# A chunked gated scan on TensorE: three blocks of small products per group in place of four, with the group's outputs formed one block later

**Profile.** The page is one execution under the profiler, slowest core; times in us unless marked ns, Lnnn a source line. Parts: engine busy times, 40 slices in busy tenths (PEclk is TensorE's granted clock), DMA queues, the critical chain, the costliest instruction groups (busy, mean ns, idle before and its releaser), DMA issues.

```text
span 1824.3 us, 45913 instructions; the slowest of 8 cores (1815.0 to 1824.3 us)
## 1 busy us (share of the span) xinstructions
PE 1754.0 (96%) x17221; PEld 1158.8 (64%) x17376; DVE 1223.9 (67%) x2008; ACT 921.2 (50%) x1768; POOL 92.1 (5%) x123
## 2 busy tenths in 40 slices
PE   3899999999999999999999999999999999999999
PEld 1566666666666666666666774848575766767584
DVE  2176756575788888888886547575757565666656
ACT  3446776767666676667675440615142332425160
POOL 1000000000011111111110000000000000000000
PEclk9999999999999999999999999999999999999999
DMA  9927646664586677775864632112131313030301
GB/s 177 173 88 199 164 128 167 181 160 131 146 187 162 183 171 185 160 186 168 175 161 133 224 122 82 59 43 97 41 99 35 105 36 105 30 110 24 115 2 64
DMA packets 208190, 227.11 MB, mean 124 GB/s; under 512 B 139204, under 2 KB 155748, under 8 KB 207080
## 3 DMA queue, kind: packets, MB, share of 16 engines
q1 hardware_dynamic: 196728, 196.37, 40.3%
q0 software_dynamic: 11248, 27.79, 6.8%
HBM read 157.01 MB, written 47.19 MB: 112 GB/s over the span
## 4 chain that ended last, share of the span: by engine, by line
PE 88%; DVE 4%; DMA 3%; issue 2%; ACT 1%; SPq 0%; DVEq 0%; ACTq 0%; POOLq 0%
PE pD L780 18%; PE pD L760 10%; PE pU L1046 8%; PE pU L1024 7%; PE pB L1046 6%; PE pB L1024 6%; PE pD L1046 5%; PE pD L1024 4%; PE pD L824 4%; PE pT L1046 3%; PE pT L1024 3%; DMA Kt<-IAKp 2%; PE pD L810 2%; PE pD L789 1%; DMA wgk_sb<-wgk 1%
## 5 line engine op out<-in xcount | busy, mean ns | idle before, releaser
L1113 ACT ACTIVATE e_scr<-pD 128x512 f32<-128x512 f32 x128 | 76.6, 599 | 125.4 <-PE pD L780 125.1
L1329 DVE TENSOR_TENSOR M_sb<-pU,consts_s 128x512 bf16<-128x512 f32 x128 | 82.4, 686 | 80.0 <-PE pU L882 79.9
L1230 ACT ACTIVATE cpx<-pU 128x512 f32<-128x512 f32 x38 | 22.7, 597 | 223.9 <-PE pU L1024 216.7
L780 PE MATMUL pD<-wgc_sb,xn_fm 128*128 128x512 bf16 x512 | 122.5, 382 | 5.9 <-ACT e_scr L1113 2.8
L780 PE MATMUL pD<-wgk_sb,xn_fm 128*128 128x512 bf16 x510 | 122.1, 382 | 2.3 <-issue 2.2
L760 PE MATMUL pD<-xn_fm,wq_sb 128*128 128x256 f16 x1024 | 119.9, 273 | 2.8 <-ACT Q_fm L1103 2.8
L780 PE MATMUL pD<-wv_sb,xn_fm 128*128 128x512 bf16 x467 | 116.8, 387 | 5.7 <-issue 4.2
L760 PE MATMUL pD<-xn_fm,wk_sb 128*128 128x256 f16 x1024 | 121.5, 275 | 0.0
L824 PE MATMUL pD<-wo_sb,attn 128*128 128x512 bf16 x478 | 113.4, 379 | 3.7 <-issue 2.9
L1046 PE MATMUL pB<-W2q,h_fm 128*128 128x512 fp8e4 x512 | 115.7, 379 | 0.0
L760 PEld LDWEIGHTS pD<-xn_fm,wk_sb 128*128 128x128 bf16 x1024 | 98.5, 99 | 17.8
(11 more groups left out here) (189 smaller groups left out, 3938.6 us busy)
## 6 DMA issues: line engine op xcount, KB each, us to landing
wstage<-w SPq DMA_DIRECT2D x96, 512.0 KB, 4.5
wstage<-w SPq DMA_DIRECT2D x64, 256.0 KB, 3.3
xB_sb<-x SPq DMA_DIRECT2D x32, 512.0 KB, 4.8
y<-xB_sb SPq DMA_DIRECT2D x32, 512.0 KB, 5.2
x_sb<-x SPq DMA_DIRECT2D x30, 512.0 KB, 5.0
ypart<-out_sb SPq DMA_DIRECT2D x32, 256.0 KB, 2.7
yp_sb<-ypart SPq DMA_DIRECT2D x32, 256.0 KB, 2.6
xnpart<-xn_fm SPq DMA_DIRECT2D x14, 512.0 KB, 5.7
```

What stands on the lines that cost most here:

```text
L780: mm = e.matmul(out[:, :], xn_fm[(cc // 2) % 2][:, at:at + 128], W[n][:, D * k + 512 * h:D * k + 512 * (h + 1)], start=(kind == "v" and k ...
L1113: e.activation(e_scr[:, 512 * h:512 * (h + 1)], src[:, :], AF.Exp, scale=-1.0).then_inc(s_ev, 1)
L1230: e.activation(cpx[n % 2][:, :], sets[n % 2][0][:, :], AF.Copy).then_inc(s_cpx, 1)
L1329: return e.tensor_tensor(four(dst, 128), four(src[:, :], 128), mask[:, None, :].to_broadcast([128, 4, 128]), ALU.mult)
```

**Starting point.**

- time, median of 3: 1823.35 us (1822.33 to 1823.38)
- profiled execution: time, span: 1825.93 us, 1824.3 us
- spans of the eight cores: 1815.0 to 1824.3 us
- granted TensorE clock: 0.995 to 0.998 of full speed
- busy: PE, PEld, DVE, ACT, POOL: 1754.0, 1158.8, 1223.9, 921.2, 92.1 us
- chain that ended last: PE 88%, DVE 4%, DMA 3%, issue 2%, ACT 1%
- 200 to 400 us: PE, DVE, ACT busy: 196.01, 127.58, 140.70 us
- 400 to 600 us: PE, DVE, ACT busy: 192.59, 152.61, 130.10 us

**Computes.**

```python
def step(carry, inp):                       # one token of the scan, 16 heads of 64
    S_K, C_QV, G = carry
    q_t, k_t, v_t, aK_t, aC_t = inp
    gate_outer = aK_t[..., :, None] * aK_t[..., None, :]
    C_QV_prev = aC_t[..., None] * C_QV
    k_t_C = einsum('bhk,bhkv->bhv', k_t, C_QV_prev)
    G = aK_t[..., None] * G + k_t[..., :, None] * k_t_C[..., None, :]
    S_K = gate_outer * S_K + k_t[..., :, None] * k_t[..., None, :]
    C_QV = C_QV_prev + q_t[..., :, None] * v_t[..., None, :]
    S_C = einsum('bhij,bhjv->bhiv', S_K, C_QV)
    return (S_K, C_QV, G), einsum('bhk,bhkv->bhv', q_t, S_C - G)

xn = layernorm(x)                           # x: (8, 4096, 1024)
# q, k, v = xn @ W; aK, aC = sigmoid(xn @ Wg + bg)
y = x + scan(q, k, v, aK, aC) @ W_o
y = y + gelu(xn @ ternary(W1).T + b1) @ ternary(W2).T + b2     # FF = 4096
```

**Modification.** A group now has three blocks. `scores(n)` is the old step_a. After one dense product comes `turn_over(n - 1)`: outputs of the group before (old step_d) interleaved with the key product of this group (old step_b), by form of tile, and then the state terms. `weights_of_values(n)` is the old step_c. So two gaps are full and one, between scores and `turn_over`, holds one dense product. The outputs take a dense bank ("o") in place of `pT`, U has two buffers, the state terms go to `pU` alone, and the attention outputs have three half-size buffers. The rounding of feed-forward weights is on ScalarE, and v of chunk 0 is formed ahead of the scan. Two feed-forward products follow the last group.

```diff
@@ gap_units
     if c % 2 == 0:
-        gaps = [gk, gc + cum[0][0:1], [v[0], cum[0][1]], [v[1], cum[1][0]], wo + cum[1][1:2],
-                q[0:2] + col, q[2:3], q[3:4]]
+        gaps = [gk, wo[0:1], [gc[0], ck[0]], [gc[1], ck[1]], [v[0], cc[0]], [v[1], wo[1], cc[1]] + col,
+                q[0:2], q[2:4]]
     else:
-        gaps = [gk, k[0:2], [cum[0][0], gc[0]], [gc[1], k[2], cum[0][1]], [k[3], cum[1][0]],
-                [v[0], cum[1][1]], [v[1], wo[0]] + col, wo[1:2]]
+        gaps = [gk, k[0:1], [gc[0], ck[0]], [gc[1], ck[1], k[1]], k[2:4], [cc[0], cc[1]] + col,
+                [v[0], wo[0]], [v[1], wo[1]]]
     if c == 0:
-        w = [("v", 0, 0), ("v", 0, 1)]
-        gaps = [[w[0], cum[0][0]], [w[1], cum[0][1]], [v[0], cum[1][0]], [v[1], cum[1][1]],
-                q[0:1], q[1:2] + col, q[2:3], q[3:4]]
+        gaps = [[v[0], ck[0]], [ck[1]], [cc[0], v[1]], [cc[1]], [], col, q[0:2], q[2:4]]
     elif c == 1:
+        gaps = [[k[0], ck[0]], [k[1]], [k[2], ck[1]], [k[3]], [v[0], cc[0]], [cc[1]] + col,
+                [v[1], wo[0]], [wo[1]]]
     elif c == 2:
+        gaps = [[v[0], ck[0]], [wo[0]], [ck[1], v[1]], [cc[0]], [wo[1], cc[1]], col, q[0:2], q[2:4]]
...
     if c == CH - 1:
-        return [ffn[5:7], ffn[7:9], ffn[9:11], ffn[11:13], ffn[13:15], ffn[15:16], wo[0:1], wo[1:2]]
+        return [ffn[4:6], ffn[6:7], ffn[7:9], ffn[9:10], ffn[10:12], ffn[12:13], wo + ffn[13:14], []]
+def last_units(CH):
+    return fill_units()[14:16] + [("wo", CH - 1, 0), ("wo", CH - 1, 1)]
@@ tensor_a
-                def step_a(c, g):
+                def scores(n):
...
-                        e.wait_ge(s_SC, n)
+                        e.wait_ge(s_Mm, n)
...
-                        e.wait_ge(s_Gst, n)
+                        e.wait_ge(s_Wn, n)
...
+                def turn_over(n):
+                    o = dense_bank(dense.at[("o", n)]) if n >= 0 else None
+                    if n >= 0:
+                        of_state(n, o)          # outputs: state x F, state x X   (quarter tiles)
+                    if n + 1 < NG:
+                        of_state_next(n + 1)    # first half of the old step_b    (quarter tiles)
+                    if n >= 0:
+                        of_values(n, o)         # outputs: V x M, W x U           (half tiles)
+                    if n + 1 < NG:
+                        of_keys(n + 1)          # K x U, becomes F                (half tiles)
+                    if n >= 0:
+                        state_terms(n)          # terms of the three states       (half tiles)
+                def weights_of_values(n):
                     e.wait_ge(s_F, n + 1)
+                    if n > 0:
+                        e.wait_ge(s_Gst, n)
+                        e.wait_ge(s_SC, n)
...
                     for s in range(8):
-                        (step_a, step_b, step_c, step_d)[s % 4](c, s // 4)
-                        for u in gaps[s]:
+                        n = 2 * c + s // 4
+                        if s % 4 == 0:
+                            scores(n)
+                        elif s % 4 == 2:
+                            weights_of_values(n)
+                        ahead = 1 if s % 4 == 0 else 0
+                        for u in gaps[s][:ahead]:
                             piece(u)
+                        if s % 4 == 0:
+                            turn_over(n - 1)
+                        for u in gaps[s][ahead:]:
+                            piece(u)
+                turn_over(NG - 1)
@@ scalar_a
+                def to_int(i):                  # taken from VectorE
+                    w = wstage[i % 2][:, :]
+                    e.wait_ge(q_ld[i % 2], loaded(i))
+                    e.activation(w, w, AF.Identity, scale=colst[:, i // 32:i // 32 + 1],
+                                 bias=cbias[:, 3:4]).then_inc(s_int, 1)
@@ vector_a, the loop over s
-                        (step_a, step_b, step_c, step_d)[s % 4](c, s // 4)
+                        if s % 4 == 0:
+                            step_a(c, s // 4)
+                            step_b(c, s // 4)
+                            if n > 0:
+                                step_d((n - 1) // 2, (n - 1) % 2)
```

More of the change, by code:

```diff
@@ L76, in gap_units @@
     if c == CH - 2:
-        return [[u for u in g if there(u)] for g in gaps[:5]] + [ffn[0:2] + col, ffn[2:3], ffn[3:5]]
+        return [[u for u in g if there(u)] for g in gaps[:6]] + [ffn[0:2], ffn[2:4]]
     if c == CH - 1:
-        return [ffn[5:7], ffn[7:9], ffn[9:11], ffn[11:13], ffn[13:15], ffn[15:16], wo[0:1], wo[1:2]]
+        return [ffn[4:6], ffn[6:7], ffn[7:9], ffn[9:10], ffn[10:12], ffn[12:13], wo + ffn[13:14], []]
     return [[u for u in g if there(u)] for g in gaps]
+def last_units(CH):
+    return fill_units()[14:16] + [("wo", CH - 1, 0), ("wo", CH - 1, 1)]
 def first_units():
@@ L105, in __init__ @@
         for c in range(CH):
-            for g in gap_units(c, CH):
-                self.order += g
-        self.order += [("wo", CH - 1, 0), ("wo", CH - 1, 1)]
+            for s, g in enumerate(gap_units(c, CH)):
+                ahead = 1 if s % 4 == 0 else 0
+                self.order += g[:ahead]
+                if s % 4 == 0 and 2 * c + s // 4 > 0:
+                    self.order.append(("o", 2 * c + s // 4 - 1))
+                self.order += g[ahead:]
+        self.order += [("o", 2 * CH - 1)] + last_units(CH)
         self.at = {u: i for i, u in enumerate(self.order)}
@@ L132, in sum_slots @@
     where = [(c, s) for c in range(CH)
-             for s in ((), (3, 5, 7), (1, 2, 3, 5, 6, 7))[min(c, 2)]]
-    where = [(c, s) for c, s in where if c % 6 < 5 or s not in (3, 5)]
+             for s in ((), (4, 5, 7), (0, 2, 4, 5, 6, 7))[min(c, 2)]]
     return {w: j for j, w in enumerate(where[:64])}
@@ L171, in sums_kept @@
         v = c - self.first - 1
-        return [(v, {3: 0, 5: 1}[s])] if 0 <= v < 16 and s in (3, 5) else []
+        return [(v, {4: 0, 7: 1}[s])] if 0 <= v < 16 and s in (4, 7) else []
 def build(T=4096):
@@ L315, in build @@
             Zt = [sbA("Zt%d" % i, [128, D], BF16) for i in range(2)]
-            U_sb = sbA("U_sb", [128, 2 * 512], BF16)
+            U_sb = [sbA("U_sb%d" % i, [128, 2 * 512], BF16) for i in range(2)]
             B_sb = sbA("B_sb", [128, 2 * 512], BF16)
@@ L326, in build @@
             ERst = [sbA("ERst%d" % i, [128, 8], F32) for i in range(2)]
-            attn = [sbA("attn%d" % i, [128, D], BF16) for i in range(2)]
+            attn = [sbA("attn%d" % i, [128, 512], BF16) for i in range(3)]
             out_sb = sbA("out_sb", [128, D], BF16)
@@ L563, in sync_a @@
                             store_xn(1)
-                        if c == CH - 3 and s in (2, 3, 4, 5):
-                            if s == 2:
+                        if c == CH - 3 and s in (4, 5, 6, 7):
+                            if s == 4:
                                 stored(4)
                                 e.wait_ge(s_dense, dense.at[("k", NT - 1, 3)] + 1)
-                            load_w1(e, 0, s - 2)
-                        if c == CH - 2 and s in (3, 4, 5, 6):
-                            if s == 3:
+                            load_w1(e, 0, s - 4)
+                        if c == CH - 2 and s in (4, 5, 6, 7):
+                            if s == 4:
                                 stored(8)
                                 e.wait_ge(s_dense, dense.at[("g", CH - 1, 1, 1)] + 1)
-                            load_w1(e, 1, s - 3)
+                            load_w1(e, 1, s - 4)
                         if c % 2 == 0:
-                            if s == 3 and c + 1 < CH:
+                            if s == 4 and c + 1 < CH:
                                 turn_kp(c + 1)
-                            if s == 5 and c + 1 < CH:
+                            if s == 6 and c + 1 < CH:
                                 turn_z(c + 1)
@@ L648, in sync_b @@
                 e.wait_ge(s_st, NG)
-                e.wait_ge(s_Oe, NG)
+                e.wait_ge(s_ev, dense.ev[("o", NG - 1)])
                 load_w2(e, W2_ORDER[5])
@@ L685, in spread @@
                     if c > 0:
-                        e.wait_ge(s_dense, dense.at[("col", c - 1)] + 1)
-                    e.tensor_tensor(four(R_sb[:, :], 64), idst[:, None, :].to_broadcast([128, 8, 64]),
+                        e.wait_ge(s_dense, dense.at[("o", 2 * c - 2)] + 1)
+                    e.tensor_tensor(four(R_sb, 64), idst[:, None, :].to_broadcast([128, 8, 64]),
                                     last(EA).unsqueeze(2).to_broadcast([128, 8, 64]),
@@ L728, in tensor_a, with dense_bank @@
             def tensor_a(e):
[L729 to L732, removed]
+                def dense_bank(i):
                     if i >= 3:
@@ L738, in piece @@
                             e.wait_ge(s_ev, dense.ev[b])
+                    return pD[i % 3]
+                def piece(u):
+                    kind, cc = u[0], u[1]
+                    i = dense.at[u]
+                    out = dense_bank(i)
```

(142 more changed lines are left out.)

78 lines of the change are left out of this document (27 added, 51 removed).

**Estimate beforehand.** TensorE was taken to bound the scan, busy over 96% in most stretches. Merge savings of 18 to 28 us plus up to 6 for the entry, against 3 to 6 of short gaps, gave 23 less: 1800 us, range 1786 to 1818.

**Outcome.** The edit cost 1.1% of the run time.

The kernel took 1844.84 us (1840.64 to 1866.62, 5 runs) against 1823.38 us of before in the same session: ratio 1.0109, interval 1.0095 to 1.0122. By this ratio it is 20 us slower. The prediction was 1800 us, with a range up to 1818 us.

The account below looks back on a forecast made before the run.

Parts of the forecast that it names:

- Rounding on ScalarE: Rounding of feed-forward weights moves from VectorE to ScalarE, which was said to have room (65 to 70% busy); no cost given.
- The gaps elsewhere than in chunks 0 and 2: Outside those chunks, a 1.9 us dense product plus state products cover the mask; short gaps in chunks 0 and 2 cost 3 to 6 us.
- The gain of the merge: Running step_b inside the block of outputs and state products saves form switches: 0.29 to 0.45 us per group, 18 to 28 us.
- the entry: About 0.1 us before the first small product of the separate key-product excursion; its removal adds up to 6 us of gain.
- The strongest way to the other side: ScalarE holds up bank evictions, or VectorE's longer chain reaches TensorE late: 0.8 us per group, 51 us, giving 1851 us; slower 0.10.
- The end of the scan: The scan, bounded by TensorE, was said to run until about 960 us.
- The 35 waits without a releaser: In the scan, 35 dense products were said to lose 5.6 us in all to switches, over 560 us and 36 groups.

**Why the prediction was wrong.**

Two stretches of the traces set the runs side by side: four groups, from the score product of group 38 to that of group 42 on the profiled core (before 657.42 to 719.09, after 668.09 to 730.77), and in the same way the 36 groups from 24 to 60, as the median of the eight cores and their range.

| kernel | four groups, us | 36 groups, us | time, ratio to before |
|---|---|---|---|
| before | 61.7 | 557.1 (556.1 to 558.9) | 1 |
| changed | 62.7 | 564.1 (564.0 to 564.7) | 1.0109 |
| changed, other order in odd chunks | 61.2 | 552.6 (551.2 to 554.8) | 1.0021 |
| changed, rounding on VectorE | 60.4 | 544.9 (544.4 to 545.2) | 0.9999 |
| changed, weight load ahead of the transposing DMA | 62.7 | 564.1 (564.0 to 564.6) | 1.0046 |
| changed, all three edits | 59.8 | 540.5 (539.6 to 541.8) | 0.9897 |
| the same, key product alone again | 61.0 | 549.2 (548.9 to 550.1) | 0.9984 |
| all three edits, merged block not interleaved by form | 60.7 | 547.7 (547.4 to 548.9) | 0.9942 |

- **Main cause.** TensorE came to wait for ScalarE to free one of the three dense banks: 25.5 us between 200 and 760 us in four rows of waits on the profiled core (20.5 us on core 0, whose trace has more of the records), where before one wait of 2.3 us for the mask was the longest and those for ScalarE were 0.4 us at most. Three edits that keep every product and the merged block (a running sum moved ahead of the last key projection in odd chunks, rounding back on VectorE, the weight load issued ahead of a transposing DMA) took 39 us off the changed kernel (1.0109 to 0.9897 of before), and left 1.2 us of waits between 534 and 990 us on the profiled core. So the change gained some 19 us and lost 39. None of the edits was tried on the kernel before, so a part of the 39 could be a gain that it would have had as well.
- **Rounding on ScalarE** was taken to be free, because ScalarE was 65 to 70% busy. This is the step that failed first. One rounding took 1.23 us on ScalarE and 0.75 us on VectorE, and ScalarE went from 332 to 396 us busy in the 500 us from 500 on. Giving it back alone brought 20 us. What counted was not the share but that ScalarE works in order: a rounding in front of the move of v or k keeps the bank, and every later dense product, waiting.
- **The gaps elsewhere than in chunks 0 and 2** were held to be covered, since a dense product of 1.9 us hides the mask. The mask was hidden indeed. The count left out the other side: the last key projection, two running sums and a column sum in a row take TensorE little over 2 us, and ScalarE two activations (about 1 us) per sum. Moving one sum ahead of that projection alone brought 16 us. So the costs were 39 us for the three causes together, where the sum had 3 to 6 us, and these for chunks 0 and 2. For those two chunks the size was near, by luck: on the profiled core TensorE waited there 3.1 us for the state sums of VectorE (1.3 us on core 0) and 0.4 us for F, but not for the mask.
- **A weight tile requested late** was not in the prediction at all. A transposing DMA moved from step 3 to step 4 in even chunks, ahead of the load of the next tile in SyncE's queue; ScalarE waited up to 6.36 us for the tile, with the moves of W and q behind it, and TensorE up to 3.5 us for q. The load put ahead alone brought 11 us.
- **The gain of the merge** was sound in kind and put too high. It was given as 0.29 to 0.45 us per group, 18 to 28 us, with up to 6 for the entry; undoing the merge within the three edits cost 16 us, 0.25 us per group. The key product alone was read as 0.91 us, 0.45 above the 0.46 in which it streams. But 0.22 us of this, 0.16 of it shown as idle, was a bias product of the next projection, whose record is missing on the profiled core. On core 0 the same place takes 0.68 us (503.96 to 504.64), and 58 of its 64 groups take this long within 0.01 us. The excess is then 0.23 us, and 63 of them are 14.5 us. The 35 waits without a releaser, 5.6 us, were missing records as well.
- **The strongest way to the other side** named the right mechanism, evictions held up behind roundings and exponentials, with 0.8 us per group; measured were 39 us, 0.6 us per group. It got a chance of 0.10. The trace could have given more: the long activations, the two per sum and the rotation by three banks were all in sight, and laying ScalarE's work of one odd chunk beside the new order of dense products could have shown the wait.
- **The end of the scan** was read as about 960 us; the score product of the last group starts at 1050.87 us in the kernel before. Nothing in the sum hangs on it, as it counts groups.

That merging saves the changes of form is shown by undoing it and by undoing the interleaving alone (0.24 and 0.20 us per group in the 36 groups). The remaining 3 us (19 less 16) of the kernel with three edits are the sum of two larger parts that no run isolated: with the key product alone the 36 groups take 7.9 us less than before, and the rest of the kernel takes some 5 us more.

**What to carry to other kernels.**

When products are reordered over a small rotation of PSUM banks, lay the evicting engine's queue beside the new order: short products next to each other cost the evictor as much as long ones, and a long in-order piece in front of an eviction counts in full, whatever the engine's busy share. The Trainium skill, "TensorEngine Tiling (Array Packing)", PSUM Bottleneck, says that tiling speeds up TensorE but not the evacuation of PSUM; here the trace agrees for the tiled score products, of which eight take 0.24 us on TensorE and the mask that moves them out takes 1.29 us on VectorE. The running sums, on the whole array, are as lopsided: 0.2 us on TensorE against about 1 us on ScalarE. An issue queue is an engine too: an item that waits holds up the independent loads behind it, which cost 11 us here. Before a short span in a trace is taken as a price, compare it on another core: a product without a record turns into idle time, here 0.22 us of 0.91.

**What the runs showed of the hardware.**

A change of tile form between small products took about 0.10 us in the starts (0.32 to 0.34 us to the next start where eight products of one form take 0.22 to 0.25), and two more such changes per group cost 0.20 us per group over 36 groups; the kernel, with 63 of them, was 8 us longer. The way back to a dense product costs no more than a change between two small forms: 0.34 us from 504.30 to 504.64. The elementwise rounding of 128x1024 fp32 in SBUF took 0.75 us on VectorE and 1.23 to 1.29 us on ScalarE.
